# Two-layer cross attention on one core: the maxima's transpose in another bank, and the first layer's value matmuls in two bursts

### What does this kernel compute?

```python
text_out = softmax(q_h @ k_h.T * scale) @ v_h                 # 77 text keys, 20 heads
scores   = q_h @ ip_k_h.T * scale                             # 435 image keys
sem      = softmax(q @ k_text.T * scale) @ text @ ip.T * scale
fused    = scores + SEM_SCALE * sem[:, None]                  # first layer only
ip_out   = (softmax(fused) * spatial_mask) @ ip_v_h
out      = (text_out + ip_out) @ Wout + bout + residual
```

### What does the change do?

The transposed maxima go to `misc`, the bank of the output projection, in all items; before, they went to the first `by_key` bank up to item 8 and to `misc` after it. The waits follow the bank: the by-key half 4 now waits for the reader of half 2, and no longer for `take_m_rows`. The first layer's value matmuls, which stood at steps 3 (chunk 0), 6 and 7 (chunks 1 and 2) and 11 (chunk 3), stand at steps 5 (chunks 0 and 1) and 11 (chunks 2 and 3). ScalarE's copy of the sums moves from step 10 to step 12 in the first layer. The transposes of the output and their copies by ScalarE, which share `misc`, move to steps 9 and 10.

```diff
-PE_TURN_O, PE_TURN_VALUES, PE_Q1 = ((4, 7), (15, 12), 15)
-PE_PV = ((3, 6, 7, 11), (2, 2, 10, 10))
+PE_TURN_O, PE_TURN_VALUES, PE_Q1 = ((9, 9), (15, 12), 15)
+PE_PV = ((5, 5, 11, 11), (2, 2, 10, 10))
 PE_OUT = (15, 14)
 EXP_AT = ((8, 2, 4, 6, 14, 10, 12, 14), (0, 2, 4, 6, 8, 10, 12, 14))
-ACT_TAKE, ACT_COPY, ACT_HI = ((6, 6), (10, 10), 15)
+ACT_TAKE, ACT_COPY, ACT_HI = ((6, 6), (12, 10), 15)
...
-PE_YT, ACT_YT, POOL_BIAS, ACT_OT = (5, 6, 3, 6)
+PE_YT, ACT_YT, POOL_BIAS, ACT_OT = (9, 10, 3, 10)
...
+        turned_max = misc[:, 0:S // 2].bitcast(BF16)
...
-                if i == TURN[layer] // 2 + 1 and turned and not beside_scores(n):
-
-                    pe.wait_ge(m_row_out.sem, m_row_out.at(n, g + 2))
-                else:
-                    bank_read(n, layer, g, i)
+                bank_read(n, layer, g, i)
...
-            def turn_max(n, g, during):
+            def turn_max(n, g):
                 pe.wait_ge(m_split.sem, m_split.at(n, 4 * (g + 1)))
                 pe.wait_ge(m_row_out.sem, m_row_out.at(n, g))
-                if beside_scores(during):
-
-                    pe.wait_ge(y_ready.sem, y_ready.at(during - 1, 1 if g == 3 else 0))
-                    pe.wait_ge(q1_rest.sem, q1_rest.at(B - 1, 1))
+                if g == 3 and y_here(n):
+
+                    pe.wait_ge(y_ready.sem, y_ready.at(n - 1, 1))
+                if g == 4 and q1_here(n, n // B):
+
+                    pe.wait_ge(q1_rest.sem, q1_rest.at(n - 1, 1))
...
-                if beside_scores(n + 1) and n < ITEMS - 1:
+                if n < ITEMS - 1:
                     pe.wait_ge(m_row_out.sem, m_row_out.at(n + 1, 3))
...
                 pe.wait_ge(y_ready.sem, y_ready.at(n, 1))
+                pe.wait_ge(m_row_out.sem, m_row_out.at(n + 1, 4))
...
                         if at == TURN[layer] and not (final and g == NG - 1):
-                            if not beside_scores(n):
-                                bank_read(n, layer, g, at // 2 + 1)
```

More of the change, by code:

```diff
@@ L289, in exps @@
             return HALVES * g + sum((EXP_AT[layer][k], k) <= (EXP_AT[layer][i], i) for k in range(HALVES))
[L291 to L297, removed]
         def y_here(n):
@@ L720, in bank_read, with by_key @@
                                                                else exps(layer, g - 1, i + 6)))
-            def by_key(n, layer, g, i, slot, turned=True):
+            def by_key(n, layer, g, i, slot):
                 j, part = divmod(i, 2)
@@ L768, in turn_values @@
                 mm.then_inc(values_ready.sem, 1)
-            def turn_max(n, g, during):
+            def turn_max(n, g):
                 pe.wait_ge(m_split.sem, m_split.at(n, 4 * (g + 1)))
                 pe.wait_ge(m_row_out.sem, m_row_out.at(n, g))
-                if beside_scores(during):
-                    pe.wait_ge(y_ready.sem, y_ready.at(during - 1, 1 if g == 3 else 0))
-                    pe.wait_ge(q1_rest.sem, q1_rest.at(B - 1, 1))
+                if g == 3 and y_here(n):
+                    pe.wait_ge(y_ready.sem, y_ready.at(n - 1, 1))
+                if g == 4 and q1_here(n, n // B):
+                    pe.wait_ge(q1_rest.sem, q1_rest.at(n - 1, 1))
                 for t in range(QT):
-                    mm = pe.transpose(turned_max(during)[:, t * P:(t + 1) * P], mpart_wide[:, t * MR:t * MR + P], id_b[:, :])
+                    mm = pe.transpose(turned_max[:, t * P:(t + 1) * P], mpart_wide[:, t * MR:t * MR + P], id_b[:, :])
                 mm.then_inc(m_turned.sem, 1)
@@ L830, in _ @@
                 if i == 3:
-                    turn_max(0, 0, 0)
+                    turn_max(0, 0)
             def item(n, layer, slot):
@@ L842, in item @@
                             if BY_KEY_AT[layer][i] == at:
-                                by_key(n, layer, g, i, slot, turned=not (final and g == NG - 1))
+                                by_key(n, layer, g, i, slot)
                         if at == TURN[layer] and not (final and g == NG - 1):
-                            if not beside_scores(n):
-                                bank_read(n, layer, g, at // 2 + 1)
                             if g < NG - 1:
-                                turn_max(n, g + 1, n)
+                                turn_max(n, g + 1)
                             else:
-                                turn_max(n + 1, 0, n)
+                                turn_max(n + 1, 0)
                         if at == PE_TURN_VALUES[layer] and before:
@@ L951, in copy_scores, with take_m_rows @@
                                ACT.Copy).then_inc(s_copied.sem, 1)
-            def take_m_rows(n, g, during):
+            def take_m_rows(n, g):
                 act.wait_ge(m_turned.sem, m_turned.at(n, g + 1))
                 act.wait_ge(m_row_in.sem, m_row_in.at(n, g))
-                act.activation(mrow[:, :], turned_max(during)[0:MR, :], ACT.Copy).then_inc(m_row_out.sem, 1)
+                act.activation(mrow[:, :], turned_max[0:MR, :], ACT.Copy).then_inc(m_row_out.sem, 1)
             def copy_pv(n, g):
@@ L968, in take_oT @@
                         .then_inc(oT_ready.sem, 1)
-            take_m_rows(0, 0, 0)
+            take_m_rows(0, 0)
             for s in (*unit_stored, sem_k32_stored, sem_k_stored):
@@ L986, in item @@
                         if at == ACT_TAKE[layer] and g < NG - 1:
-                            take_m_rows(n, g + 1, n)
+                            take_m_rows(n, g + 1)
                         elif at == ACT_TAKE[layer] and not (edge and n == ITEMS - 1):
-                            take_m_rows(n + 1, 0, n)
+                            take_m_rows(n + 1, 0)
                         if at == ACT_COPY[layer] and g > 0:
```

### What did one profiled run look like?

One profiled execution on the slowest core, in us unless ns is written; L12 is line 12 of the kernel. 1 busy time (PEld: TensorE's weight loads), 2 busy tenths in 40 slices (PEclk: granted clock), 3 DMA queues, 4 the chain that ended last, 5 costly groups with the idle time before them and its releaser, 6 DMA issues.

```text
span 840.4 us, 18723 instructions
## 1 busy us (share of the span) xinstructions
PE 790.5 (94%) x5952; PEld 432.5 (51%) x5952; DVE 618.9 (74%) x1569; ACT 523.2 (62%) x1099; POOL 311.1 (37%) x789
## 2 busy tenths in 40 slices
PE   5999999779999999999999999999999999999996
PEld 3666766424454555545454545454544545445443
DVE  6444443668888888888888888877778787877871
ACT  2444443336776776777677767676767676776764
POOL 1222222224546454554554464523233232322321
PEclk9999999959999999999999999999999999999998
DMA  8999999943243334243334332323233232332310
GB/s 241 349 309 295 304 313 350 318 167 98 65 134 99 122 88 141 74 123 119 104 101 132 108 99 72 99 66 106 70 90 85 72 87 72 87 87 71 88 29 27
DMA packets 94347, 114.79 MB, mean 137 GB/s; under 512 B 8349, under 2 KB 73885, under 8 KB 94237
## 3 DMA queue, kind: packets, MB, share of 16 engines
q1 hardware_dynamic: 94260, 113.72, 44.9%
HBM read 59.80 MB, written 49.96 MB: 131 GB/s over the span
## 4 chain that ended last, share of the span: by engine, by line
PE 73%; issue 8%; DVE 7%; ACT 4%; SPq 4%; DMA 2%; POOL 0%; ACTq 0%; DVEq 0%; POOLq 0%
PE pv_bank L757 17%; PE by_key L739 16%; PE by_query L706 12%; PE by_query L623 5%; PE by_key L744 5%; ACT probs L943 3%; DVE fused L1083 3%; PE misc L801 2%; PE pv_bank L767 2%; DVE probs L1112 2%; DMA qs<-mrow 2%; PE by_query L634 2%; SPq L350 1%; PE by_query L653 1%; PE by_key L677 1%
## 5 line engine op out<-in xcount | busy, mean ns | idle before, releaser
L943 ACT ACTIVATE probs<-by_key 128x512 f32<-128x512 f32 x440 | 243.5, 590 | 59.0 <-PE by_key L739 54.8
L739 PE MATMUL by_key<-qs,ks 120*128 120x256 bf16 x1280 | 229.4, 276 | 13.8 <-DMA qs<-mrow 5.8
L706 PE MATMUL by_query<-ks,qs 96*128 96x512 bf16 x640 | 212.3, 387 | 7.7 <-DVE mx L1083 6.8
L757 PE MATMUL pv_bank<-probs,vtile 128*32 128x256 f32 x2560 | 179.2, 386 | 6.6 <-issue 5.2
L739 PEld LDWEIGHTS by_key<-qs,ks 120*128 120x128 bf16 x1280 | 98.4, 98 | 160.3 <-issue 69.9
L943 ACT ACTIVATE probs<-probs 128x512 f32<-128x512 f32 x200 | 117.0, 623 | 88.3 <-DVE probs L1112 88.3
L1086 DVE TENSOR_REDUCE mx<-by_query 128x2 f32<-128x870 f32 x160 | 168.9, 1056 | 0.0
L1075 DVE TENSOR_REDUCE mx<-by_query 128x2 f32<-128x154 f32 x320 | 100.8, 315 | 61.2 <-PE by_query L706 57.7
L524 POOL TENSOR_TENSOR weighed<-weighed,mask_sb 128x64 f32<-128x64 f32 x80 | 23.5, 294 | 293.7 <-DVE weighed L1096 293.7
L757 PEld LDWEIGHTS pv_bank<-probs,vtile 128*32 128x32 f32 x2560 | 63.7, 108 | 91.5 <-issue 53.3
L1083 DVE CUSTOM_DVE_ANT_0 fused<-by_query,ctx_sb 128x435 bf16<-128x435 f32 x160 | 92.0, 604 | 0.0
(11 more groups left out here) (120 smaller groups left out, 955.8 us busy)
## 6 DMA issues: line engine op xcount, KB each, us to landing
ks<-k_stack SPq DMA_DIRECT2D x80, 288.0 KB
k_stack<-probs SPq DMA_DIRECT2D x48, 384.0 KB, 4.6
qs<-q_stack SPq DMA_DIRECT2D x80, 144.0 KB
sem_k_dram<-probs SPq DMA_DIRECT2D x16, 512.0 KB, 4.7
sem_k<-sem_k_dram SPq DMA_DIRECT2D x12, 512.0 KB, 5.0
k_stack<-probs SPq DMA_DIRECT2D x48, 96.0 KB, 3.3
q_stack<-probs SPq DMA_DIRECT2D x24, 192.0 KB, 2.3
q_stack<-q_parts SPq DMA_DIRECT2D x24, 192.0 KB, 3.2
```

The lines of the kernel that those rows point to most:

```text
L706: mm = pe.matmul(by_query_bank[j % 2][:, t, :], qs[0:MROW, g, j, t * P:(t + 1) * P], ks[0:MROW, g, j, :], start=True, stop=True)
L739: mm = pe.matmul(o[:, c * S:(c + 1) * S], ks[0:KROWS, g, j, k * P:(k + 1) * P], qs[0:KROWS, g, j, :], start=(not here or c == 0), stop=not ...
L757: mm = pe.matmul(pv_bank[VW * j:VW * (j + 1), 0:S], vtile[:, g, c, j, :], probs[:, (HG * g + j) % RING, c * S:(c + 1) * S], start=(c == 0) ...
L943: act.activation(place, src, ACT.Exp, scale=SCALE).then_inc(probs_ready.sem, 1)
```

### How fast was the old version?

| what | value |
|---|---|
| time, median of three | 839.74 us |
| time of the profiled execution | 842.15 us |
| its span | 840.4 us |
| TensorE matmul busy | 790.5 us (94%) |
| VectorE busy | 618.9 us (74%) |
| ScalarE busy | 523.2 us (62%) |
| GpSimd busy | 311.1 us (37%) |
| stretch 220 to 300 us (first layer): TensorE / VectorE / ScalarE busy | 77.79 / 68.82 / 57.80 us |
| granted clock of TensorE in that stretch | 1.00 |
| stretch 700 to 820 us (second layer): TensorE / VectorE / ScalarE busy | 115.71 / 93.44 / 82.98 us |

### Did it help?

New time over old: 1.0161, so slower.

The changed kernel takes 855.54 us (median of four, 854.05 to 856.03) beside 840.81 us for the kernel before in the same session: 1.0161 times as long, 95% interval 1.0146 to 1.0176. Its profiled execution has a span of 853.4 us; the one before had 840.4 us.

A forecast was written before the change was run, and what follows sets the result against it. TensorE was taken to set the first layer's pace (busy 77.79 of 80 us). A 1.29 us stall less 0.3 us won adds 0.9 us a group, about 35 us over 39 groups: 875 us, range 856 to 887.

The forecast's parts named there:

- the late copy: First layer: ScalarE's copy of the sums, behind half 6's exponential, ends near 306.27; TensorE's transpose starts about 306.35, not 305.06.
- a stall of 1.29 us in every group: First layer, half 6 to the transpose of the sums: about 2.17 us, so TensorE stalls 1.29 us per group.
- the wait at step 3: First layer, before the value burst: most of TensorE's some 0.25 us idle per group, hidden by the burst at step 5.
- The term of 0.3 us a group for the bursts: First layer: hidden waits plus one burst less (perhaps 0.07 us) save about 0.3 us a group, 12 us over 40 groups.
- The forecast net of 0.9 us: First layer: the stall less the 0.3 us won lengthens each group by 0.9 us, about 35 us over 39 groups.
- The bank, judged as of little use: Bank of the maxima: frees by-key half 4 of a wait that the two-chunk burst already covered.
- The second layer: Output's copies, now behind the copy of the sums: at most 2 us either way.

### Why was the prediction right in its direction and wrong in its size?

**What it said.** It forecast a slower kernel, because ScalarE's copy of the sums, moved behind the exponential of half 6, has to wait for VectorE's addition to that half, and TensorE's transposes of the sums wait for the copy: 1.29 us in each first-layer group, less 0.3 us won by the new bursts, so about 35 us. Measured were 14.7 us (840.81 to 855.54 us).

**The main cause of the outcome: the late copy.** This held. The profile of the changed kernel has 39 waits of the transposes for the copy in the first layer, 1.06 us each, where the kernel before had none there. With the copy alone put back to step 10, ahead of the exponential of half 6, the changed kernel took 824.79 us, 2.2% less than the kernel before (843.33 us in that session); with the copy alone moved to step 12 the kernel before took 869.53 us, 3.2% more. From half 6 to the transposes I forecast 2.17 us; it is 2.11 us with the late copy and 0.88 us without it. The copy would fit in ScalarE's idle time: with it ahead of the exponential of half 6, that exponential waits 0.64 us for VectorE all the same.

**The step that failed: a stall of 1.29 us in every group, with only 0.3 us to set against it.** The forecast said that everything of the next group stands behind the transposes, so that their whole delay lengthens the group. The delay was right (1.22 us measured), its price was not. With the late copy alone in the kernel before, a plain group (one without work on the output) grew by 0.37 us (8.84 to 9.21 us) and an item of five groups by 3.70 us, 0.74 us a group. In the changed kernel the late copy costs 4.10 us an item (44.40 against 48.50 us), 0.82 us a group, and 0.59 us in a plain one. Over the kernel it cost 26 us (843.33 to 869.53 us) and 29.4 us (by the spans, 824.0 and 853.4 us), where 39 stalls of 1.29 us are 50 us.

Why the delay cost less shows in two chains that start at the same half 6 and run side by side. One is TensorE's own: the transposes of the sums, then the next group's first matmuls, up to its first value matmul. The other goes over VectorE: it adds to halves 6 and 7, takes maxima, and weighs the sums, and by the program the first value matmul waits for that too. VectorE's multiplication (`weighed`) starts 3.28 us behind half 6, within 0.01 us, in all six kernels and in every group of the first layer but its first and its last, wherever the copy stands. In a plain group of the kernel before, half 6 starts at 304.18 and TensorE comes early to its by-query matmuls and the value matmul of step 3, and waits; its first value matmul starts 3.67 us behind half 6:

```profile
307.23 0.39 PE L706 MATMUL by_query<-ks,qs 96*128 96x512 bf16 x1 [0.18 <-DVE mx L1083]
307.46 0.29 DVE L1096 TENSOR_TENSOR weighed<-pv_bank,inv 128x128 f32<-128x128 f32 x1
307.85 0.64 PE L757 MATMUL pv_bank<-probs,vtile 128*32 128x256 f32 x8 [0.23 <-issue]
```

With the late copy alone, half 6 starts at 313.26, and the first value matmul 4.05 us behind it, without a wait:

```profile
316.54 0.29 DVE L1096 TENSOR_TENSOR weighed<-pv_bank,inv 128x128 f32<-128x128 f32 x1
317.31 0.64 PE L757 MATMUL pv_bank<-probs,vtile 128*32 128x256 f32 x8
```

So a delay of 1.22 us became 0.38 us: the rest replaced waiting that was there before. The forecast had the wait at step 3 on record, but counted it as won by the new bursts, and at its recorded size.

- *The bursts did not win all of it.* By-query's wait for VectorE stands ahead of the value burst, not behind it as the prediction has it, and the burst at step 5 does not hide it: with the copy at step 10 and the new bursts it is still 2.1 us in 11 waits from 220 to 500 us, as in the kernel before. With the late copy alone in the kernel before, it was gone.
- *Recorded idle time is less than a wait costs.* In the kernel before, the two by-query matmuls at step 3 and the start of the value burst behind them stood 0.57 and 0.62 us apart (306.66, 307.23, 307.85); in the changed kernel, without waits, such matmuls follow each other after 0.22 us, and the burst after 0.31 us. So 0.66 us were lost where the records show 0.18 and 0.23 us. A by-query matmul is recorded with 0.38 us at a spacing of 0.22 us: their records overlap, and a wait also takes away the overlap, which the record books as busy.
- *The two gains together.* From the transposes of the sums to half 6 of the same plain group it took 7.95 us in the kernel before, 7.10 us with the late copy alone and 6.72 us in the changed kernel. So 0.85 us came back by the late copy itself and 0.38 us by the bank and the bursts, as much together as the 1.22 us that the copy cost. A plain group stayed at 8.83 us (8.84 before).

**The term of 0.3 us a group for the bursts.** As an average it was not far off: bank, bursts and the output's steps, with the copy at step 10, took 1.32 us off an item (45.72 to 44.40 us), 0.26 us a group, and 9.7 us off 35 groups of the first layer (319.2 to 309.5 us), where I had 12 us for 40. But the parts differ: the two plain groups of an item won 0.60 and 0.66 us, and the group with the output projection lost 0.29 us. That a plain group wins 0.6 us, where 0.41 us of idle time is recorded in it, also shows that busy time is no bound. The same kernel did 640 recorded matmuls against 618 in the stretch from 220 to 300 us, at nearly the same busy time. Its row of that stretch (length, then busy us and count of TensorE's matmuls and weight loads, VectorE, ScalarE and GpSimd, granted clock, DMA share, GB/s):

```profile
220.00:300.00 80.00, 78.30 (x640) 42.48 (x640) 69.26 (x229) 57.82 (x118) 42.85 (x95) 1.00 0.37 107
```

The Trainium skill, on the page "Perfetto Trace Analysis", section "Identifying the Most-Contended Engine", says that matmul busy share is not a good measure of how close a kernel is to its roofline (the chip's peak rate), because matmuls are pipelined. These traces agree: the busy time of the stretch moved from 77.79 to 78.30 us, the plain group from 8.84 to 8.24 us.

**What it left out: groups are not alike.** I multiplied one group by 39. In two groups of an item TensorE has the output projection or the query projection right behind the transposes of the sums. There, in the kernel before, it came to step 3 too late to wait for VectorE: the first value matmul stood 3.87 and 4.50 us behind half 6. So there was no wait for the late copy to replace, and with the late copy alone these two groups grew by the whole 1.28 and 1.29 us (9.25 to 10.53 us, 9.67 to 10.96 us), which is the stall that I had forecast for all of them. The other three grew by 0.37 to 0.39 us. This is how the two groups look in the changed kernel, where each projection stands behind a full wait:

```profile
289.29 0.44 PE L756 MATMUL pv_bank<-id_f,sums 128*128 128x128 f32 x2 [1.06 <-ACT sums L951]
289.56 1.25 PE L792 MATMUL misc<-wo_sb,oT 128*128 128x160 f32 x8
290.65 0.38 PE L728 MATMUL by_key<-qs,ks 120*128 120x256 bf16 x2
...
300.00 0.44 PE L756 MATMUL pv_bank<-id_f,sums 128*128 128x128 f32 x2 [1.06 <-ACT sums L951]
300.27 0.60 PE L811 MATMUL misc<-x_sb,wq_sb 128*128 128x256 f32 x2
...
302.00 0.38 PE L728 MATMUL by_key<-qs,ks 120*128 120x256 bf16 x2
```

The loss of the changed kernel is all in the groups with work on the output: 10.71 against 9.25 us, 10.56 against 9.67 us and 9.58 against 9.05 us, less 0.1 us won in the plain ones: 2.8 us an item. Over the seven items measured (35 groups, 319.2 to 335.9 us) these are 16.7 us, all in the last six, as the first has neither projection in it and grew by 0.05 us only. The forecast net of 0.9 us fits one group in five: the plain ones grew by nothing, the others by 1.46, 0.89 and 0.53 us.

**The bank, judged as of little use.** I took by-key half 4's wait for the copied maxima as covered by the burst ahead of it, which was true only of the old place of the bursts. With the two bursts alone, in the old bank, the kernel took 864.59 us, with 34.6 us of waits of half 4 for that copy; with the new bank and the output's new steps the same bursts gained 8.4 us.

**The second layer.** I allowed at most 2 us either way; what follows the seven items gained 4.1 us. The transposes of the output, which by the program wait for ScalarE's row copy, waited 4.1 us in seven waits at step 7, and not at all at step 9.

**What stays open.** That the late copy replaces waits at step 3 is read from start times in both pairs of kernels with and without it; no run took VectorE's additions or maxima out of the way. What limits the 8.24 us of a plain group with the copy at step 10 was not tested by itself. Of what the change wins, the bursts (8.4 us over the kernel) were run alone, the bank and the output's steps only together.

### What carries over to other kernels?

Put a copy that another engine waits for ahead of work that itself has to wait. ScalarE kept its program's order here: it stood idle for 1.28 us in front of the late exponential although the copy behind it could have run. Before you price a delay, follow every chain from the same instruction to the next point where they meet, and price only what the longest one grows by: the same 1.22 us cost 0.37 us in a group where TensorE waited for VectorE anyway, and 1.28 us in one where it did not. So price groups with extra work apart from the plain ones. Do not count one wait twice, once as won by a new order and once as left for the delay to lengthen. And size a wait by start-to-start spacings with and without it, not by the recorded idle time.

### What was not expected of the hardware?

The spacing of the pipelined matmuls against their recorded length is what surprised by its size: by-query matmuls of 512 columns, recorded with 0.38 us, start 0.22 us apart, and behind a wait the next start comes 0.35 us later than that (0.57 us), where the idle time recorded is 0.18 us. For this the Trainium skill has, on the page "Perfetto Trace Analysis", section "Tensor Engine Instruction (MATMUL, LD_WEIGHTS)", that a matmul's end in the profile is estimated from its size and a delay and is not observed. The 0.17 us between the two numbers here fit with that, but no run here measures the true end of a matmul.
